# A feed-forward with eight experts: from all experts on all rows to rows sorted by expert

## The edit

Only the two experts of a row are computed for it. During the attention and the state-space stage the norm, the logits and the choice of experts are made for the batch before (`r_stats` to `r_chain`); counts over rows, by matmuls with a triangle and with ones, give each row its place in its expert's region of a DRAM array. Two indirect DMAs per 128 rows scatter them there, each with its number, its first choice and its two shares. The feed-forward is then a stream of 55 tiles of 512 rows per pass: 16 of the shared expert and 39 of routed ones, 6 shared first, then two routed to one shared, then routed ones alone. A tile's expert comes from a map made on the chip; SyncE reads it into a register and loads rows and that expert's weights (`wbuf`, three buffers each). The products are plain float32 matmuls. The results are scattered by four indirect DMAs per routed tile to `y_dram`, read back per batch of 1024 rows and added (`combined`). The loops over batches are written out, and the start of the state-space stage no longer lies beside the feed-forward.

```diff
+        def stream():
+            order = [("s", g) for g in range(6)]
+            r, g = 0, 6
+            while r < NR_T:
+                order += [("r", n) for n in range(r, min(r + 2, NR_T))]
+                r += 2
+                if g < NG:
+                    order.append(("s", g))
+                    g += 1
+            return order
...
+            def rows_shared(r):
+                k, b, c, par, uses = r
+                sp_.wait_ge(s["r_ps"], c + 1)
+                lo = NE * REG + b * S
+                sp_.dma_start(xs_dram[lo:lo + S].rearrange("(g p j) c -> p g (j c)", p=P, j=G4),
+                              xrow[:, par].rearrange("p (g j) c -> p g (j c)", j=G4)).then_inc(s["r_ss%d" % par], 16)
+            def tails_cleared(k):
+                sp_.wait_ge(s["r_mp"], k + 1)
+                for par in range(2):
+                    sp_.wait_ge(s["r_sc%d" % par], 16 * 2 * T * (k + 1) * B // 2)
+                for e in range(NE):
+                    first = sp_.value_load(runi[0:1, e:e + 1], min_val=0, max_val=NE * REG - GT)
+                    sp_.dma_start(xs_dram[bass.ds(first, GT)].rearrange("(p j) c -> p (j c)", j=G4),
+                                  zeros[:]).then_inc(s["r_zf"], 16)
+                sp_.wait_ge(s["r_zf"], 16 * NE * (k + 1))
+            def rows_for(k, n):
+                q, what, i, own = tile(k, n)
+                if what == "s":
+                    c = k * B + own // 2
+                    sp_.wait_ge(s["r_ss%d" % (c % 2)], 16 * (c // 2 + 1))
+                reached(sp_, s["r_dt"], q - 2)
+                reached(sp_, s["r_dn"], 5 * routed_until(k, n - 2))
+                if what == "s":
+                    lo = NE * REG + own * GT
+                    rows = xs_dram[lo:lo + GT]
+                else:
+                    first = sp_.value_load(mapi[0:1, 0, own:own + 1], min_val=0, max_val=NX * REG - GT)
+                    rows = xs_dram[bass.ds(first, GT)]
+                sp_.dma_start(xbuf[:, q % 3], rows.rearrange("(p j) c -> p (j c)", j=G4)).then_inc(s["r_dx%d" % (q % 3)], 16)
+                if what == "r":
+                    e = sp_.value_load(mapi[0:1, 1, own:own + 1], min_val=0, max_val=NE)
+                    done = [m for m in range(n) if stream()[m][0] == "r"]
+                    if len(done) >= 3:
+                        sp_.wait_ge(s["r_db"], k * NQ + done[-3] + 1)
+                    elif k > 0:
+                        sp_.wait_ge(s["r_db"], k * NQ)
+                    sp_.dma_start(wbuf[:, i % 3], wp[bass.ds(e, 1)].rearrange("o p w -> p (o w)")).then_inc(s["r_dw%d" % (i % 3)], 16)
...
+            def expert_rows(k, b):
+                c = k * B + b
+                reached(sp_, s["r_ya"], c - 1)
+                sp_.dma_start(ycb[:, b % 2].rearrange("p t k d -> p (t k d)"),
+                              y_dram[b * 2 * S:(b + 1) * 2 * S].rearrange("(p n) d -> p (n d)", p=P)).then_inc(s["r_yl%d" % (b % 2)], 16)
+            def experts(k):
+                for n in range(NQ):
+                    if stream()[n] == ("r", 0):
+                        tails_cleared(k)
+                    rows_for(k, n)
+                all_scattered(k)
...
+            def r_scatter(r, first, end):
+                k, b, c, par, uses = r
+                if first == 0:
+                    pool.wait_ge(s["r_ps"], c + 1)
+                    if k > 0 and b == 0:
+                        pool.wait_ge(s["r_dt"], k * NQ)
+                for t in range(first, end):
+                    for n in range(2):
+                        pool.indirect_dma_start(xs_dram, bass.IndirectOffsetOnAxis(ap=pos[:, par, t, n:n + 1], axis=0),
+                                                xrow[:, par, t, :], None).then_inc(s["r_sc%d" % par], 16)
+            def experts(k):
+                for n in range(NQ):
+                    q, what, i, own = tile(k, n)
+                    if what == "s":
+                        continue
+                    for j in range(G4):
+                        pool.wait_ge(s["r_do"], i * G4 + j + 1)
+                        if j == 0:
+                            pool.wait_ge(s["r_dn"], 5 * (i + 1))
+                        pool.indirect_dma_start(y_dram, bass.IndirectOffsetOnAxis(ap=ids[:, i % 3, j:j + 1], axis=0),
+                                                ybuf[:, i % 3, j * P:(j + 1) * P], None, bounds_check=2 * B * S - 1,
+                                                oob_is_err=False).then_inc(s["r_ys%d" % (i % 3)], 16)
...
+            def e_share(k, n):
+                q, what, i, own = tile(k, n)
+                if what == "s":
+                    return
+                act.wait_ge(s["r_db"], q + 1)
+                act.wait_ge(s["r_dn"], 5 * (i + 1))
+                reached(act, s["r_ys%d" % (i % 3)], 16 * G4 * (i // 3))
+                for j in range(G4):
+                    c = slice(j * P, (j + 1) * P)
+                    act.activation(ybuf[:, i % 3, c], yb1[:, q % 2, c], ACT.Copy,
+                                   scale=shr[:, i % 3, j:j + 1]).then_inc(s["r_do"], 1)
...
+            def e_rows(k, n):
+                q, what, i, own = tile(k, n)
+                pe.wait_ge(s["r_dx%d" % (q % 3)], 16 * (q // 3 + 1))
+                reached(pe, s["r_de"], q - 1)
+                x = xbuf[:, q % 3].rearrange("p (j c) -> p j c", j=G4)
+                for j in range(G4):
+                    m = pe.transpose(PS[:, q % 2, j * P:(j + 1) * P], x[:, j, 0:D], ident)
+                m.then_inc(s["r_dt"], 1)
+            def e_hidden(k, n):
+                q, what, i, own = tile(k, n)
+                w = wbuf[:, i % 3] if what == "r" else wsh[:]
+                pe.wait_ge(s["r_de"], q + 1)
+                if what == "r":
+                    pe.wait_ge(s["r_dw%d" % (i % 3)], 16 * (i // 3 + 1))
...
+                    pe.matmul(PS[:, 2 + 2 * (q % 2) + j, :], w[:, j * F:(j + 1) * F], xTs[:, q % 2, :], start=True,
+                              stop=True).then_inc(s["r_dh"], 1)
+            def e_output(k, n):
+                q, what, i, own = tile(k, n)
+                w = wbuf[:, i % 3] if what == "r" else wsh[:]
+                pe.wait_ge(s["r_dg"], q + 1)
+                reached(pe, s["r_db"], q - 1)
+                for j in range(G4):
+                    c = slice(j * P, (j + 1) * P)
+                    m = pe.matmul(PS[:, 6 + q % 2, c], gat[:, q % 2, c], w[:, 2 * F:2 * F + D], start=True, stop=True)
+                m.then_inc(s["r_dy"], 1)
+            def experts(k):
+                pe.wait_ge(s["r_ps"], (k + 1) * B)
+                e_rows(k, 0)
+                e_rows(k, 1)
+                e_hidden(k, 0)
+                for n in range(NQ):
+                    if n + 2 < NQ:
+                        e_rows(k, n + 2)
+                    if n + 1 < NQ:
+                        e_hidden(k, n + 1)
+                    e_output(k, n)
...
-            def e_output(g, p, par):
-                e, o = ORD[p], (par * NX + p) % 2
-                if p == 0:
-                    reached(pe, s["f_yc"], g)
-                    pe.wait_ge(s["f_c3"], g + 1)
-                    pe.matmul(PS[:, 4, :], b2r[:], cw3[:], start=True, stop=False)
-                pe.wait_ge(s["f_lo"], g * NX + p + 1)
-                mm3(pe, PS[:, 4, :], w2h[:, e, :], w2l[:, e, :], gh[:, o, :], gl[:, o, :],
-                    start=False, stop=(p == NX - 1)).then_inc(s["f_o"], 1)
...
+            def rows_of_last(k, bank):
+                r = routed(k, B - 1)
+                r_chain(routed(k, B - 2), 19, RN + 1, bank)
+                r_stats(r)
+                r_mean(r)
+                r_chain(r, 0, RN + 1, bank)
+                tile_map(k)
+            def e_gate(k, n):
+                q, what, i, own = tile(k, n)
+                w = wbuf[:, i % 3] if what == "r" else wsh[:]
+                dve.wait_ge(s["r_ds"], q + 1)
+                dve.wait_ge(s["r_dh"], 2 * q + 2)
+                reached(dve, s["r_dy"], q - 1)
+                dve.scalar_tensor_tensor(gat[:, q % 2, :], PS[:, 3 + 2 * (q % 2), :], w[:, 2 * F + D + 1:2 * F + D + 2],
+                                         sil[:, q % 2, :], ALU.add, ALU.mult).then_inc(s["r_dg"], 1)
+            def e_where(k, n):
+                q, what, i, own = tile(k, n)
+                if what == "s":
+                    return
+                x = xbuf[:, q % 3].rearrange("p (j c) -> p j c", j=G4)
+                eq, far = idf[:, 0, :], idf[:, 1, :]
+                dve.wait_ge(s["r_dt"], q + 1)
+                dve.wait_ge(s["r_mp"], k + 1)
+                reached(dve, s["r_ys%d" % (i % 3)], 16 * G4 * (i // 3))
+                reached(dve, s["r_dn"], 5 * i)
+                dve.tensor_scalar(eq, x[:, :, D + 1], mpf[:, 6, own:own + 1], None, ALU.is_equal).then_inc(s["r_dn"], 1)
+                dve.tensor_tensor(far, x[:, :, D], faraway[:, own, :], ALU.add).then_inc(s["r_dn"], 1)
+                dve.wait_ge(s["r_dn"], 5 * i + 2)
```

(249 more changed lines are left out.)

1197 lines of the change are left out of this document (444 added, 753 removed).

## The program it belongs to

```python
def ffn(x):                      # x: layer norm of (8, 1024, 128)
    shared = swiglu(x @ sw1 + sb1) @ sw2 + sb2
    probs = softmax(x @ gate_w + gate_b)             # 8 experts
    topk_probs, topk_idx = top_k(probs, 2)
    cw = sum(one_hot(topk_idx, 8) * topk_probs[..., None], axis=2)
    hr = einsum('bsd,edf->ebsf', x, rw1) + rb1
    out_e = einsum('ebsf,efd->ebsd', swiglu(hr), rw2) + rb2
    return shared + einsum('ebsd,bse->bsd', out_e, cw)

x = x + attention(layernorm(x)); x = x + ffn(layernorm(x))
x = x + state_space(layernorm(x)); x = x + ffn(layernorm(x))
```

## Baseline

| what | value |
|---|---|
| time, median of 3 runs | 1547.48 us (1545.13 to 1549.04) |
| profiled execution, its own time | 1545.83 us |
| its span | 1544.0 us, 28374 instructions |
| TensorE (PE) busy | 1438.5 us, 93% |
| VectorE (DVE) busy | 1129.5 us, 73% |
| ScalarE (ACT) busy | 901.5 us, 58% |
| GpSimd (POOL) busy | 752.7 us, 49% |
| moved by DMA | 96.49 MB |

### One profiled run, no edit

How to read it: one execution, slowest core, us unless ns; L and a number is a source line. 1 busy time by engine, 2 the same in 40 slices (tenths; PEclk the granted TensorE clock), 3 DMA queues, 4 the chain that set the end, 5 groups by cost and what they waited for, 6 DMA issues and landing times. The chain is left out here.

```text
span 1544.0 us, 28374 instructions
## 1 busy us (share of the span) xinstructions
PE 1438.5 (93%) x7836; PEld 1189.0 (77%) x7836; DVE 1129.5 (73%) x3201; ACT 901.5 (58%) x1773; POOL 752.7 (49%) x802
## 2 busy tenths in 40 slices
PE   4999999999999999998999999999998999999998
PEld 3888888886777777766888778788876777777776
DVE  5677777777777777876786676767776777777775
ACT  3555555566666666675555455455435666666665
POOL 1220000025666666754544544545565666666665
PEclk9999999999999999999999999999999999999999
DMA  5000000012331331231101101101102233233232
GB/s 164 13 1 0 0 0 0 0 37 82 103 110 60 104 110 60 105 110 56 56 2 56 56 1 55 55 1 56 56 1 97 83 118 112 80 116 113 79 117 76
DMA packets 42267, 96.49 MB, mean 62 GB/s; under 512 B 4499, under 2 KB 24394, under 8 KB 41162
## 3 DMA queue, kind: packets, MB, share of 16 engines
q1 hardware_dynamic: 37964, 92.95, 17.3%
q10 hardware_dynamic: 4222, 2.60, 0.6%
HBM read 90.68 MB, written 4.85 MB: 62 GB/s over the span
## 5 line engine op out<-in xcount | busy, mean ns | idle before, releaser
L384 POOL TENSOR_TENSOR kl<-AF,kh 128x512 fp32r<-128x512 f32 x288 | 370.7, 1288 | 230.5 <-ACT kh L676 230.5
L1523 DVE SCALAR_TENSOR_TENSOR PS<-PS,b1n,AF 128x512 f32<-128x512 f32 x256 | 193.9, 758 | 114.5 <-ACT AF L667 110.7
L288 PE MATMUL PS<-AR,w1h 128*128 128x512 f32 x576 | 234.8, 408 | 18.6 <-DVE AF L1538 17.1
L667 ACT ACTIVATE AF<-PS,b1n 128x512 f32<-128x512 f32 x288 | 197.2, 685 | 90.8 <-PE PS L290 90.7
L290 PE MATMUL PS<-AR,w1l 128*128 128x512 f32 x576 | 227.5, 395 | 0.0
L289 PE MATMUL PS<-AR,w1h 128*128 128x512 f32 x576 | 227.0, 394 | 0.0
L676 ACT ACTIVATE kh<-AF 128x512 fp32r<-128x512 f32 x288 | 181.3, 629 | 58.9 <-PE PS L290 46.1
L1538 DVE TENSOR_TENSOR AF<-PS,AF 128x512 f32<-128x512 f32 x256 | 176.9, 691 | 10.8
L288 PEld LDWEIGHTS PS<-AR,w1h 128*128 128x128 f32 x576 | 108.2, 188 | 69.0 <-DVE AF L1538 43.5
L1212 PE MATMUL PS<-wt,AF 128*128 128x256 f32 x512 | 132.5, 405 | 0.0
L290 PEld LDWEIGHTS PS<-AR,w1l 128*128 128x128 f32 x576 | 108.4, 188 | 25.6
(11 more groups left out here) (273 smaller groups left out, 3132.6 us busy)
## 6 DMA issues: line engine op xcount, KB each, us to landing
AF<-cw_rows SPq DMA_DIRECT2D x128, 512.0 KB, 5.4
AF<-decay_rows SPq DMA_DIRECT2D x8, 2048.0 KB, 7.1
X<-in_L_attn_a_Q_dram SPq DMA_DIRECT2D x8, 512.0 KB, 4.1
out_dram<-X SPq DMA_DIRECT2D x16, 256.0 KB, 2.3
AF<-in_L_ffn_rw_dram ACTq DMA_DIRECT2D x1, 1024.0 KB
AF<-in_L_ffn_rw_dram ACTq DMA_DIRECT2D x1, 512.0 KB
cw_rows<-cwT SPq DMA_DIRECT2D x32, 16.0 KB
AF<-in_L_attn_b_W_in_dram ACTq DMA_DIRECT2D x1, 384.0 KB
```

Source lines behind the costliest of these rows:

```text
L288: pe.matmul(dst, ah, bh, start=start, stop=False)
L384: pool.tensor_tensor(gl[:, o, :], gw[:, p % 3, :], fp(gh[:, o, :]), ALU.subtract).then_inc(s["f_lo"], 1)
L667: act.activation(sil[:, o, :], PS[:, 2 * o, :], ACT.Silu, bias=b1[:, ORD[p], 0:1]).then_inc(s["f_s"], 1)
L1523: m = dve.scalar_tensor_tensor(gw[:, 0, :] if p == 0 else h, h, b1[:, ORD[p], 1:2], sil[:, o, :], ALU.add, ALU.mult)
```

## Expected

The prediction took the one-tile loop through the row buffers, not TensorE, to bound the passes. It summed 1547 + 110 (two passes with bubbles, +55 each) + 65 (routing in the other stages) to 1720 us, range 1540 to 1950.

## On the chip

Change in run time: +32.2%.

The kernel with the change takes 2047.42 us (median of 3 runs, 2042.11 to 2047.73) against 1547.48 us: a ratio of 1.322, 95% interval 1.318 to 1.327. It is slower by 500 us and lies outside the range.

A forecast was written before the change was run, and what follows sets the result against it.

The forecast's parts named there:

- its loop: Feed-forward tiles: a row load waits for small VectorE operations behind the next tile's gate; 7.5 us per routed tile.
- The routing in the two other stages: Attention and state-space stages: routing loads VectorE and adds 128 scatters each to GpSimd, about +65 us.
- The two passes: Feed-forward: six shared tiles at 4, thirty mixed at 6.2, nineteen at 7.5, about 350 us per pass.
- TensorE's work: Feed-forward: 3.8 us per tile, 209 us per pass; not expected to bind.
- the price of the hidden matmuls: Step of the tile loop before the gate: hidden matmuls 0.8 us, then silu 0.69.
- Bubbles: Around the passes: about 40 us before each, 50 after the first, 60 after the second; with the passes, +55 per pass.
- a scatter would bind the loop: GpSimd in the passes: a scatter, unpriced, would bind instead at over 1.9 us, four per tile.
- The other side: Loads land early enough for tiles at TensorE's 3.8 us, passes together 280 us shorter, about 1440 us; chance of faster 0.2.

## Afterwards

### Why the prediction was wrong: the direction held, two terms were too small

The forecast was slower, 1720 us within 1540 to 1950; it measured 2047. The main cause of the outcome is the load of rows into one of three buffers, which waits for small VectorE operations that stand behind the next tile's gate, so that load, matmuls, silu and gate run one after another in every tile. With only those operations moved ahead of the gate the kernel took 1747.94 us, 299.5 less. The second cause is the routing placed in the state-space stage and before the second pass: left out, 189.0 us less. Both together, 489.1 of the 500.

The first cause stood in the forecast as its loop; what failed is the size of two terms. The routing in the two other stages was put at 65 us and took 203: the attention is 70 us longer from its first row maximum to its last, the state-space stage 133 us from its first decay scan to its last. The two passes were put at 350 us each and took 415 and 414 from the first tile to the last; some 20 us of each excess are a gap behind the first six tiles, the rest is the time of a tile. These two steps hold 267 of the 327 us by which the forecast fell short, in about equal parts.

- *TensorE's work falls to 3.8 us per tile, but will not bind.* Right that it does not bind. It is busy for 58 to 64 us of 100 in the passes, 326 of 340 before, and waits 336 us for rows. The work was even less: the first shared tiles followed each other every 3.0 us.
- *The loop is one tile long and takes 7.5 us.* Its steps were right and its time was not: routed tiles took 9.2 us where no shared tile relaxes them, and 7.2 instead of 6.2 where two routed tiles alternate with a shared one. The step that failed here is the price of the hidden matmuls, one of them at full clock (0.8 us), then silu: 1.5 us until the gate. The gate needs both matmuls, and started 3.7 us after the first of them. In the wait before, TensorE stands still for some 4 us per tile, and the granted clock was 0.73 in the mean; the trace has it at one of its two levels, 1.2 and 2.4 GHz, at any time, and from the start of one hidden matmul to the next it is 1.7 us at the lower and 0.86 at the higher. Shown by adding work: with the output matmuls issued three times the granted clock was 0.91, that stretch 2.0 us, the tile 7.9, and the kernel 48.8 us faster. So of the 2.2 us that were missing some 1.7 are the clock and 0.5 the second matmul. A wait cost twice, once as itself and once in the clock of what followed. The Trainium skill, "TensorE: Matmul & The Clock Gate", section "What's actually happening", states that a clock gate runs TensorE at half its clock when it has been idle. Both runs agree: 0.73 with the waits, 0.91 with work in them.
- *Bubbles of 40 us before each pass, 50 after the first, 60 after the second.* Those after the passes were too small: from the last tile to the first decay scan 75 us, to the end of the kernel 69. Before the second pass the 40 us came out by luck: from the last decay scan to the first tile it is 46 us, in the kernel before 7, but the fifty-odd small steps took 14 us of it, about 0.25 each and not 0.76, and the rest is the end of the stage and the norm and logits of the last rows. What the forecast left out comes behind the six shared tiles, another 25 and 23 us until the first routed one. Without the second pass's scatters the 23 were 6.8, so about 16 us of them is the wait until the last rows have been scattered.
- *Routing in the two other stages costs 65 us in all.* This is the other step that failed: it measured 203. It was reckoned from free time on VectorE and GpSimd, and they still had it (253 and 239 of 390 us busy). But the engines work in order, and the routing stands in line with operations of the stage: two scatters of 1.29 us ahead of GpSimd's step, for whose result TensorE waits, and some thirty small VectorE operations per batch, about 0.25 us from start to start, for which TensorE waits at the routing's own matmul (18.6 us in five batches). A batch of the state-space stage went from about 56 to 79 us: 68 without the scatters, 56 to 57 without any routing. TensorE's waits show in its clock as well, 0.86 in that stage against 0.96 before and 0.95 without the routing. With the scatters behind the step's own operations the kernel was 33.9 us faster, so the place is part of their price and not all of it. In the attention a batch went from 38.6 us to 47 in the second, which carries only the first part of the routing, and to about 50 from the third, where its last small operations and the scatters join; that was read from the trace, no run takes it apart, and the cause of these 70 us stays open.
- *At over 1.9 us a scatter would bind the loop.* It takes 1.29 us from start to start, four of them 5.2 us per tile, hidden behind 9.2. With the loop shortened to 5.3 us they and the loop are level.
- *The other side, 1440 us.* It needed tiles at TensorE's pace. Even with the loop shortened and the second routing gone the kernel took 1558.28 us against 1543.37 for the kernel before.

### What to carry to other kernels

A third of the expert work is not a third of the time when each tile's input waits for the end of the tile before: follow one buffer from its release to its next use, through every in-order engine on the way, before counting operations. An operation that only frees a buffer should stand in an engine's order where its own inputs are ready, not behind the next tile's long operations. Free time on an engine does not make additions to it free: in an in-order engine what counts is which operation of the critical path stands behind them, and that holds for the matmuls of the added work, too, which can stop TensorE.

### What the runs showed of the hardware

Adding matmuls to a waiting TensorE made the kernel faster: twelve output matmuls per tile instead of four, granted clock 0.91 instead of 0.73 in the same 100 us of the first pass, 48.8 us less in all.

An indirect DMA of 128 rows holds GpSimd for 0.99 us (results, 312 of them) or 1.01 us (sorted rows, 256), with 0.30 us to the next, and lands 2.3 us after its issue:

```profile
L462 POOL DMA_INDIRECT expert_rows<-AF,ids x312 | 309.1, 991 | 526.2 <-ACT AF L633 451.1
...
L450 POOL DMA_INDIRECT sorted_rows<-xrow,pos x256 | 259.7, 1014 | 159.2 <-DVE pos L1370 82.9
...
expert_rows<-AF,ids POOLq DMA_INDIRECT x312, 2.3
```

The Trainium skill, "DMA: Bandwidth & Descriptors", section "Anatomy of one DMA — SWDGE (gpsimd) path", gives about 2.0 us plus the bytes over 436 GB/s for a DMA issued by GpSimd. For 64 KB that makes an estimate of 2.15 us, and the trace agrees with 2.3.
